# Feed-forward: the second product of the gated hidden layer as one float32 product

### What does this kernel compute?

```python
h = (h - mu) / jnp.sqrt(var + 1e-05) * lg + lb
h = h @ w1 + b1
a, g = jnp.split(h, 2, axis=-1)
h = a * jax.nn.gelu(g, approximate=False)
x = x + h @ w2 + b2
...
for l in range(DEPTH):          # DEPTH = 2
    x = _layer(x, ...)
```

### What was edited?

The weights of the second product are loaded once in float32 at the start and are no longer split. The gated product gets three buffers in place of two and is multiplied as it is, in float32: three `matmul` calls per chunk in place of nine. The copies that made the high part (ScalarE), the subtractions that made the low part (GpSimd, and VectorE at the end) and the copies of the weights are gone. Writing the gated product now waits for the second product of the chunk before.

```diff
...
         w1l = sb("w1l", [128, 2, 2 * HID], F32R)
-        w2h = sb("w2h", [114, 2, 3, D], F32R)
-        w2l = sb("w2l", [114, 2, 3, D], F32R)
+        w2 = sb("w2", [114, 2, 3, D])
         wb = sb("wb", [128, 3 * D])
...
                            tb=[arena(sc, [4 * DH]) for _ in range(4)], ysl=arena(sc, [CH]), ysf=arena(sc, [CH]),
-                           hf=[arena(sc, [CH]) for _ in range(2)])
+                           hf=[arena(sc, [CH]) for _ in range(3)])
                 rows4 = lambda ap: ap.rearrange("p a b c -> p (a b c)")
...
                 e.e.dma_start(BR.w1[:, l, :], a["L0_ffn_w1"][l]).then_inc(S.ld_ffw, 16)
+            for l in range(2):
+                for i in range(3):
+                    e.e.dma_start(w2[0:CW[i], l, i, :], a["L0_ffn_w2"][l, C0[i]:C0[i] + CW[i], :]).then_inc(S.ld_w2, 16)
...
                 e.wait_ge(S.ld_attw, 32 * (l + 1))
-            e.wait_ge(S.w_lo, 2)
-            for l in range(2):
-                for i in range(3):
-                    e.e.dma_start(raw_w2(l)[0:CW[i], i, :], a["L0_ffn_w2"][l, C0[i]:C0[i] + CW[i], :]).then_inc(S.ld_w2, 16)
             layer_turns(1)
             e.wait_ge(S.tr_st, 16 * 2 * NT)
-        def raw_w2(l):
-            return BS.stage[:, 384 * l:384 * l + 384].rearrange("p (i d) -> p i d", d=D)
...
-            if p == NC - 2 and i == 2:
-                return BL.o.rearrange("p b h d -> p (b h d)")[0:CW[i], :]
             if p < NC - 1:
-                return BL.hf[(p + i) % 2][0:CW[i], :]
+                return BL.hf[i][0:CW[i], :]
             return BL.PT[p - NC + 1][0:CW[i], i // 2, i % 2 * CH // 2:(i % 2 + 1) * CH // 2]
...
                 l = layer_of(C)
-                e.wait_ge(S.w_2l, 2)
+                e.wait_ge(S.ld_w2, 16 * 6)
                 for i in range(3):
-                    e.wait_ge(S.ff_lo, 3 * (NP * u + C) + i + 1)
-                    wd = slice(0, CW[i])
-                    mm = halves(e.e, PS[:, bank, wide(C)], w2h[wd, l, i, :], w2l[wd, l, i, :], hidden(HH, C, i), hidden(HL, C, i),
-                                more=i > 0, stop=i == 2)
+                    e.wait_ge(S.ff_hf, 3 * (NP * u + C) + i + 1)
+                    mm = e.e.matmul(PS[:, bank, wide(C)], w2[0:CW[i], l, i, :], product(C, i), start=i == 0, stop=i == 2)
                 mm.then_inc(S.ff_m2, 1)
...
             if u == 1:
+                e.wait_ge(S.ff_ge, 3 * (NP * u + Z1) + 1)
                 result(5, 1)
...
                 e.e.copy(BO.ob[g][:, 0:n, :].rearrange("p a b -> p (a b)"), PS[:, bank, 0:128 * n]).then_inc(S.ou_ca, 1)
-            def high_hidden(C, i):
-                n = 3 * (NP * u + C) + i
-                e.wait_ge(S.ff_hf, n + 1)
-                e.wait_ge(S.ff_m2, NP * u + min(C, NC - 2))
-                e.e.copy(hidden(HH, C, i), product(C, i)).then_inc(S.ff_hi, 1)
...
             e.e.preload_act_table_set("natural_log_exp_and_others")
-            high_hidden(B, 0)
-            high_hidden(B, 1)
             deviation(Z1, 7)
...
                 gelu_there(Z0, i, bank)
-            high_hidden(B, 2)
             for i, bank in enumerate((1, 6, 3)):
                 gelu_there(Z1, i, bank)
-            for i in range(3):
-                high_hidden(Z0, i)
-            for i in range(3):
-                high_hidden(Z1, i)
             if u == 0:
...
                 e.wait_ge(S.ff_ge, n + 1)
-                if C < NC - 2 or C == NC - 2 and i < 2:
-                    e.wait_ge(S.ff_lo, n - 2 + 1)
+                if C < NC - 1:
+                    e.wait_ge(S.ff_m2, NP * u + C)
                 else:
...
-            def low_hidden(p, i):
-                e.wait_ge(S.ff_lo, 3 * (NP * u + NC - 1))
-                e.wait_ge(S.ff_hi, 3 * (NP * u + p) + i + 1)
-                e.e.tensor_tensor(hidden(HL, p, i), product(p, i), hidden(HH, p, i).bitcast(F32),
-                                  ALU.subtract).then_inc(S.ff_lo, 1)
             def split_normed(p):
...
                 gated(Z1, i, bank)
-            for i in range(3):
-                low_hidden(Z0, i)
             add_second(B, 4)
-            for i in range(3):
-                low_hidden(Z1, i)
             add_second(Z0, 7)
...
-            def low_hidden(C, i):
-                e.wait_ge(S.ff_hi, 3 * (NP * u + C) + i + 1)
-                e.e.tensor_tensor(hidden(HL, C, i), product(C, i), hidden(HH, C, i).bitcast(F32),
-                                  ALU.subtract).then_inc(S.ff_lo, 1)
             def add_residual(C):
...
                     low_for_attention(chunk_at(s, -1))
-                if chunk_at(s, 13) is not None:
-                    low_hidden(chunk_at(s, 13), 0)
-                    low_hidden(chunk_at(s, 13), 1)
-                if chunk_at(s, 14) is not None:
-                    low_hidden(chunk_at(s, 14), 2)
                 if chunk_at(s, 12) is not None and chunk_at(s, 12) >= NCH:
...
             add_residual(NC - 1)
-            for i in range(3):
-                low_hidden(NC - 2, i)
             if u == 0:
...
```

More of the change, by code:

```diff
@@ L29 @@
 NC = 2 * NCH
-UNDER = 19104
+UNDER = 19616
 def Names(**kw):
@@ L62, in build @@
             "sa_tr sa_tok sa_sc sa_ex sa_hi sa_lo sa_z sa_n sa_pv sa_out "
-            "w_hi w_lo w_g w_2h w_2l w_c w_1h w_1l w_bm w_bb "
+            "w_hi w_lo w_g w_c w_1h w_1l w_bm w_bb "
             "tb_ld tr_ld tr_sc tr_st ys_l sl_hi sl_lo ys_f sf_hi sf_lo "
@@ L66, in build @@
             "la_v la_va la_own la_past la_s la_e la_d la_rc la_ot la_ox la_oe la_po la_out la_k0 "
-            "ff_cen ff_sq ff_var ff_ln ff_rs ff_nf nh_hi nh_lo ff_g ff_ev ff_ge ff_l ff_hf ff_hi ff_lo ff_m2 ff_out "
+            "ff_cen ff_sq ff_var ff_ln ff_rs ff_nf nh_hi nh_lo ff_g ff_ev ff_ge ff_l ff_hf ff_m2 ff_out "
             "res wv_w wv_p wv_c wv_sq wv_dd wv_mn wv_dm wv_rd wv_sum wv_ch wv_nb wv_gm wv_ga wv_cw wv_sg wv_ex wv_v wv_bc wv_bm "
@@ L512, in self_attention_act @@
                     e.e.copy(wqh[:, l, :], BS.stage).then_inc(S.w_hi, 1)
[L513 to L517, removed]
             act_end(e)
@@ L577, in self_attention_pool @@
             scale_turns(1)
[L578 to L582, removed]
             plain_pool(e, x1, 1, (0, 2))
@@ L630, in fed @@
             return t[:, 0, (2 + p % 2) * CH:(3 + p % 2) * CH] if p < NC - 1 else t[:, 0, cols(p)]
[L632 to L635, removed]
         def chunk_at(s, r):
@@ L1240, in layers_act @@
                     first_weights()
-                if chunk_at(s, 13) is not None:
-                    high_hidden(chunk_at(s, 13), 0)
-                    high_hidden(chunk_at(s, 13), 1)
-                if chunk_at(s, 14) is not None:
-                    high_hidden(chunk_at(s, 14), 2)
                 if chunk_at(s, -2):
```

### What does the profiler show before the change?

The page is one execution under the profiler, slowest core; times in us unless marked ns, Lnnn a source line. Parts: engine busy times, 40 slices in busy tenths (PEclk is TensorE's granted clock), DMA queues, the critical chain, the costliest instruction groups (busy, mean ns, idle before and its releaser), DMA issues.

```text
span 1601.3 us, 46848 instructions
## 1 busy us (share of the span) xinstructions
PE 1438.7 (90%) x19077; PEld 1142.3 (71%) x19077; DVE 1265.7 (79%) x1704; ACT 1289.3 (81%) x1970; POOL 1123.2 (70%) x690
## 2 busy tenths in 40 slices
PE   5999987889999999999997767889999999999998
PEld 3777865667777777777776554667777777777776
DVE  6777757878888888888875866888888888888875
ACT  4876867778888888888886857688888888888886
POOL 3332206778888888888873645878888888888873
PEclk8999999999999999999999878999999999999999
DMA  4312003665656556665560003665666556665662
GB/s 100 113 47 83 28 7 77 133 118 117 121 121 118 115 123 118 121 119 114 118 103 12 0 7 71 127 125 118 121 121 117 118 119 121 121 118 120 118 99 69
DMA packets 359858, 157.50 MB, mean 98 GB/s; under 512 B 299410, under 2 KB 335836, under 8 KB 359644
## 3 DMA queue, kind: packets, MB, share of 16 engines
q1 hardware_dynamic: 359644, 154.51, 48.1%
HBM read 27.29 MB, written 6.29 MB: 21 GB/s over the span
## 4 chain that ended last, share of the span: by engine, by line
PE 35%; ACT 24%; DVE 15%; POOL 10%; issue 8%; DMA 6%; SPq 1%; DVEq 0%; ACTq 0%; POOLq 0%
PE PS L200 5%; DMA t<-t 5%; POOL t L1489 5%; PE PS L202 5%; PE PS L201 5%; POOL t L1495 4%; DVE t L1310 3%; ACT t L1095 3%; ACT t L1116 3%; ACT t L1170 2%; ACT t L1082 2%; DVE t L1339 2%; PE PS L893 2%; PE PS L874 2%; ACT PS L1102 2%
## 5 line engine op out<-in xcount | busy, mean ns | idle before, releaser
L1489 POOL TENSOR_TENSOR t<-t 128x1024 f32<-128x1024 f32 x128 | 440.0, 3437 | 164.9 <-DVE t L1310 137.4
L1495 POOL TENSOR_TENSOR t<-t 128x512 f32<-128x512 f32 x256 | 320.7, 1275 | 18.9 <-POOL t L1489 0.9
L1304 DVE TENSOR_REDUCE t<-t 128x16 f32<-128x1024 f32 x128 | 155.9, 1218 | 93.8 <-ACT t L1082 93.8
L200 PE MATMUL PS<-wqh,HH 128*128 128x512 f32 x384 | 170.4, 444 | 34.1 <-DVE t L1310 20.0
L1082 ACT ACTIVATE t<-PS 128x1024 f32<-128x1024 f32 x128 | 131.4, 1027 | 61.3 <-PE PS L202 61.2
L1310 DVE SCALAR_TENSOR_TENSOR t<-t,PS 128x1024 f32<-128x1024 f32 x128 | 155.2, 1212 | 20.1 <-ACT t L1089 20.1
L1339 DVE TENSOR_REDUCE t<-PS 128x8 bf16<-128x1024 f32 x128 | 156.0, 1219 | 17.8 <-PE PS L823 17.8
L874 PE MATMUL PS<-t 128*64 128x65 f32 x4096 | 147.5, 224 | 24.5 <-DVE t L1373 22.8
L1095 ACT CAST t<-t 128x1024 bf16<-128x1024 f32 x128 | 133.2, 1041 | 38.5 <-POOL t L1495 36.3
L1320 DVE TENSOR_TENSOR t<-t 128x1024 f32<-128x1024 f32 x128 | 156.9, 1226 | 4.4
L1327 DVE TENSOR_TENSOR t<-t,PS 128x1024 bf16<-128x1024 f32 x128 | 155.3, 1213 | 6.2 <-ACT PS L1102 6.2
(11 more groups left out here) (252 smaller groups left out, 3611.1 us busy)
## 6 DMA issues: line engine op xcount, KB each, us to landing
t<-t SPq DMA_DIRECT2D x254, 130.0 KB, 2.4
t<-turns SPq DMA_DIRECT2D x128, 128.0 KB, 2.7
t<-yT SPq DMA_DIRECT2D x108, 128.0 KB, 2.4
t<-t SPq DMA_TRANSPOSE x304, 3.2
t<-in_c_rope SPq DMA_DIRECT2D x32, 128.0 KB, 2.2
turns<-t SPq DMA_DIRECT2D x32, 128.0 KB, 2.0
t<-in_L_attn_a_x SPq DMA_DIRECT2D x4, 512.0 KB, 6.7
t<-yT SPq DMA_DIRECT2D x16, 127.8 KB, 2.4
```

Of the source, the lines that this page charges most:

```text
L200: e.matmul(o, ah, bh, start=not more, stop=False, skip_group_check=True)
L1489: e.e.tensor_tensor(BL.tc.rearrange("p (x h) d -> p x h d", x=2), BL.qn.rearrange("p (x h) d -> p x h d", x=2), sin.to_broadcast([128, 2, ...
L1495: e.e.tensor_tensor(tv[:, :, 32 * s:32 * s + 32], tv[:, :, 32 * s:32 * s + 32], BL.tc[:, :, 32 * (1 - s):32 * (1 - s) + 32], ALU.add).then ...
```

### How long did it take before?

| | us |
|---|---|
| time, median of 3 (1599.2 to 1603.72) | 1601.43 |
| span of the profiled execution | 1601.3 |
| TensorE busy | 1438.7 (90%) |
| VectorE busy | 1265.7 (79%) |
| ScalarE busy | 1289.3 (81%) |
| GpSimd busy | 1123.2 (70%) |

### What was predicted before the run?

Inside the pipelines no engine alone was the limit: waits pass between TensorE, ScalarE and VectorE, with TensorE having least room. Sum: 1601.4 + 1.5 (TensorE) - 3 (earlier split) - 4 (ends) = 1596 us, range 1587 to 1609.

### Faster or slower?

New time over old: 0.9967, so close to no change.

| | before | after |
|---|---|---|
| time, median of 20 runs each, us | 1602.28 | 1597.72 |
| lowest and highest, us | 1598.03, 1607.02 | 1593.45, 1602.22 |
| span of the profiled execution, us | 1601.3 | 1593.9 |
| TensorE busy, us | 1438.7 | 1436.2 |
| VectorE busy, us | 1265.7 | 1258.6 |

The ratio is 0.9967 with a 95% interval of 0.9957 to 0.9977: 5.3 us less, between 3.7 and 6.9. The two profiled executions differ by 7.4 us, more than the medians do. Their first pipelines start 5.1 us apart (at 247.62 and 242.50 us by ScalarE's first squares), and in that part TensorE ran four stretches at half clock in the profiled execution before, and one in that after. That is scatter between executions, so the two traces are compared here by short stretches with the same work, and not by their total lengths.

What follows compares the result with a forecast made beforehand.

Steps and rivals of the forecast that it cites:

- TensorE goes from 2.07 to 2.58 us per chunk: Second product, each chunk: nine float32r products (2.07 us) become three float32 ones (2.58), 0.51 us more for TensorE.
- Its idle time behind the GELUs hides that, all but 0.05 us per chunk, 1.5 us: Pipelines, GELU step: TensorE's 0.57 us slack is just enough; cost taken as 0.05 us per chunk, 1.5 over 30.
- ScalarE and GpSimd mostly gain idle time; the split of the normed activations comes earlier, 0.1 us per chunk, 3 us: Pipelines, step after the GELUs: freed engines mostly idle longer; normed activations split slightly earlier, saving 0.1 us per chunk, 3 us.
- At each end 2 us are saved, 4 in all: Serial pipeline ends: copies (1.14 us) go, half-chunk products get cheaper, the wide one gives 0.5 back; 4 us saved.
- The strongest way to the other side: no usable slack, 16 us more, 1613 us: Pipelines: no usable TensorE slack, 16 us over 32 chunks, less 4 at ends; slower by over 0.3% had chance 0.23.

### Why was the prediction right, and which of its steps was wrong?

The forecast was 1596 us (1587 to 1609), 5.5 us faster. Measured were 1597.72, 5.3 us faster by the ratio of 0.9967 (0.9957 to 0.9977). Sign and size are right, the size in part by luck; one step of the sum failed and two were sized at half, with opposite signs.

The main cause: the change is two effects of opposite sign. The float32 product alone, with all copies and subtractions still made, gave a ratio of 1.0044 (1.0025 to 1.0064), 7 us slower. Taking the copies and subtractions away brings it from 1.0044 to 0.9967, 12 us faster. The traces put 5.9 of those into the pipelines (28 chunks times 0.21) and 5.8 at their two ends. Net of both effects they give 2.8 us in the pipelines (an undisturbed chunk takes 36.51 us in place of 36.61) and 3.6 us at the ends, 6.4 together, against 5.3 measured (3.7 to 6.9).

1. *TensorE goes from 2.07 to 2.58 us per chunk.* Right: the three float32 products took 2.58. The Trainium skill, "FP8 and Floating Point Precision", TensorE Precision Notes, says that true float32 takes four passes through the array. If a float32r product is one pass, a float32 one costs four of them by that rule; here it is 0.86 us against 0.23, 3.7 times, so the trace comes near it.

2. *Its idle time behind the GELUs hides that, all but 0.05 us per chunk, 1.5 us.* The mechanism is right, the term was half its size. With the copies and subtractions still made, the undisturbed period of a chunk went from 36.61 to 36.72 us, so 0.11 us per chunk, 3 us, came through. The idle time of 0.57 us was the wrong measure. Ahead of that idle time TensorE transposes an attention result that ScalarE copies, in time for that copy by about 0.4 us only; 0.51 us more work overran this, ScalarE started 0.10 us later, and TensorE's own idle time moved along with it. In the changed kernel the step with the second product kept its 10.05 us, because TensorE reached it 0.24 us earlier.

3. *ScalarE and GpSimd mostly gain idle time; the split of the normed activations comes earlier, 0.1 us per chunk, 3 us.* Right in the place, half in size. It is 0.20 us per chunk (36.71 against 36.51), 5.6 us over 28 chunks. With only the third piece's copy and subtraction put back, the period was 36.72, as with all three, and the ratio 0.9998 (0.9982 to 1.0013). So the first two pieces cost nothing on top of the third, as ScalarE's next copy waits for GpSimd's rotation anyway; what they would cost alone was not run. The third stood ahead of the low part for which TensorE idled 0.31 us.

4. *At each end 2 us are saved, 4 in all.* The total was near, 3.6 us by the traces, but by luck, and this is the step that failed. It took a 256-column float32r product at 0.21 us, nine for 1.9, and so expected each of the two half chunks to save 0.6 us on TensorE. The 0.21 was read from a stretch with a granted clock of 0.54. At full clock the product takes 0.12 us, nine take 1.06, and the three float32 ones take 1.31: 0.25 us more, not 0.6 less. What was saved in its place: two copies (1.14 us) off the path ahead of the last deviation, which make it 1.09 us shorter; and the clock. TensorE had idled 2.33 and 1.90 us ahead of the first products of the last half chunk and then ran them partly at half clock, in 2.80 and 3.53 us from the first start to the last. Now it idles 1.06 and 0.62 us, and they take 2.13 at both ends. With eight filler matmuls in that idle time of the kernel before, and no other work changed, they took 2.07 at both ends, and the stretch from there to the last addition was 1.6 and 1.5 us shorter. In the changed kernel it is only 1.0 and 0.5 us shorter, as TensorE's longer second products (0.51 us for the wide chunk and 0.25 for each half, an estimate from the prices above) take part of that back.

5. *The strongest way to the other side: no usable slack, 16 us more, 1613 us.* Not so: with TensorE's longer products and all copies and subtractions still made, the kernel was 7 us slower, at most 10.2 by the interval, and the traces put 3.1 of them into the pipelines.

What stays open: how much of the measured time is the ends'. The two comparisons that put the copies back there differ: 1 us (0.9967 to 0.9973) with the pipelines as changed, 8.5 us (0.9991 to 1.0044) with them put back as well. The traces say 2.7 to 3 us per end in both. Single executions scatter by 10 us, and intervals of about 3 us to either side do not decide it.

### What carries over to other kernels?

Before a row's duration becomes a price in a sum, read the granted clock of that stretch: here the same product took 0.12 or 0.21 us. In a pipelined loop, the worth of removed work is in its place, not its amount: of three equal copies and subtractions the one ahead of a hand-over that another engine waited for cost as much by itself as all three (0.20 us per chunk, of 5.7 us of work). And where times scatter by more than the effect, compare the undisturbed period of the loop in several traces: it told 0.10 us of 36.6 apart, where twelve runs could not. Then check it by the sum of all periods: over 24 periods, the traces of the kernels with the same work inside averaged 888.6 us before the change, 886.3 with it and 890.8 with the copies and subtractions put back.

### What was not expected of the hardware?

The clock fell after short idle times of TensorE. In the traces of the kernel before, the one with the ends put back and the one with everything put back, TensorE idled 1.90 to 2.33 us ahead of the first products of the last half chunk (Z1), and in all six cases part of them ran at half clock (2.80 to 3.59 us from the first start to the last). In the ten cases of the other kernels, with no idle time longer than 1.06 us there, none did (2.07 to 2.14 us). The Trainium skill, "TensorE: Matmul & The Clock Gate", section "What's actually happening", says that the half clock is the resting state, which activity lifts; the trace agrees with that, and the filler matmuls show it in the other direction. Elsewhere idle times of that length did not always do it: in the trace before, one of 1.85 us at 837.7 us was followed by a granted clock of 0.52, one of 1.85 at 1559.2 us and one of 1.98 at 1078.3 us by 1.00. What decides between them is not shown. So work on another engine that makes TensorE wait costs its own time, and can cost some of TensorE's as well.
